# Weights loaded in groups, early turns with the next batch's keys, values and receptances behind the output product

**Trace summary.** One profiled execution on the slowest core, in us unless ns is written; L12 is line 12 of the kernel. 1 busy time (PEld: TensorE's weight loads), 2 busy tenths in 40 slices (PEclk: granted clock), 3 DMA queues, 4 the chain that ended last, 5 costly groups with the idle time before them and its releaser, 6 DMA issues. The chain is left out here.

```text
span 1510.5 us, 16980 instructions
## 1 busy us (share of the span) xinstructions
PE 1273.7 (84%) x6050; PEld 1020.7 (68%) x6050; DVE 980.1 (65%) x1486; ACT 739.0 (49%) x1120; POOL 682.6 (45%) x519
## 2 busy tenths in 40 slices
PE   3398779999999999999987677788989999899871
PEld 1276557777877777788756555576777787788661
DVE  6777773667667576665989787863765557353732
ACT  2363343473645547355645453644463554536550
POOL 5324543436243553633867465644337055143204
PEclk9699989999999999999999899998999999999986
DMA  5000033424334352432111002022434434333143
GB/s 162 14 15 1 14 91 104 161 67 154 116 101 122 106 161 79 150 96 91 53 35 42 1 0 84 8 91 94 153 99 140 137 111 143 126 103 100 63 146 101
DMA packets 98371, 137.27 MB, mean 91 GB/s; under 512 B 9000, under 2 KB 83752, under 8 KB 98280
## 3 DMA queue, kind: packets, MB, share of 16 engines
q1 hardware_dynamic: 87408, 119.93, 24.9%
q0 software_dynamic: 4256, 10.24, 2.5%
q10 hardware_dynamic: 6624, 6.03, 1.2%
HBM read 119.64 MB, written 16.54 MB: 90 GB/s over the span
## 5 line engine op out<-in xcount | busy, mean ns | idle before, releaser
L486 POOL TENSOR_TENSOR rstd<-varis,half_neg 128x4 f32<-128x4 f32 (+1 forms) x48 | 83.7, 1743 | 463.9 <-DVE varis L1780 278.5
L1351 PE MATMUL psum<-fwv,hid 128*128 128x256 f32 x1024 | 243.7, 384 | 12.6 <-ACT hid L807 12.5
L1351 PEld LDWEIGHTS psum<-fwv,hid 128*128 128x128 f32 x1024 | 196.2, 192 | 46.0 <-ACT hid L807 15.8
L1390 PEld LDWEIGHTS psum<-xst,ew 128*128 128x128 f32 x1472 | 180.0, 195 | 33.2 <-ACT xst L872 15.5
L1390 PE MATMUL psum<-xst,ew 128*128 128x128 f32 x1472 | 184.7, 280 | 17.5 <-ACT xst L872 11.0
L1398 PE MATMUL psum<-ew,hidt 128*128 128x256 f32 x736 | 169.6, 384 | 4.9 <-ACT hidt L878 4.9
L1398 PEld LDWEIGHTS psum<-ew,hidt 128*128 128x128 f32 x736 | 140.9, 192 | 30.0 <-ACT hidt L878 6.4
L1264 PE MATMUL psum<-ident,xhat 128*128 128x128 f32 x376 | 55.4, 296 | 90.2 <-POOL xhat L490 82.9
L591 POOL DMA_INDIRECT xs<-xf_rows,token_of_slot x46 | 62.1, 1351 | 121.1 <-PE psum L1378 108.5
L1282 PE MATMUL psum<-wo,dec 128*128 128x256 f32 x256 | 81.7, 489 | 41.7 <-ACT xn L753 23.0
L1264 PEld LDWEIGHTS psum<-ident,xhat 128*128 128x128 f32 x376 | 47.3, 153 | 98.8 <-issue 73.9
(11 more groups left out here) (220 smaller groups left out, 2795.2 us busy)
## 6 DMA issues: line engine op xcount, KB each, us to landing
ew<-in_w SPq DMA_DIRECT2D x92, 1024.0 KB, 5.0
rows_ring<-in_x SPq DMA_DIRECT2D x14, 512.0 KB, 5.1
out<-rows_ring SPq DMA_DIRECT2D x14, 512.0 KB, 7.7
ys_rows<-ys ACTq DMA_DIRECT2D x46, 128.0 KB
xf_rows<-ew SPq DMA_DIRECT2D x2, 1024.0 KB, 4.4
xf<-in_x SPq DMA_DIRECT2D x2, 512.0 KB, 4.8
space<-in_f_w_key SPq DMA_DIRECT2D x1, 1024.0 KB, 7.9
fwv<-in_f_w_value SPq DMA_DIRECT2D x1, 1024.0 KB, 10.7
```

What stands on the lines that cost most here:

```text
L486: pool.tensor_tensor(dst, src, half_neg[:, 0:src.shape[1]], ALU.pow).then_inc(done, 1)
L1351: last = nc.tensor.matmul(rows4[:, k, :], hid[:, j % NHID, k * P:(k + 1) * P], fwv[:, j, :], start=j == 0 and k % 2 == 0, stop=j == FC - 1 ...
L1390: last = nc.tensor.matmul(bank_e[:, j * P:(j + 1) * P], ew1[:, c, at:at + P], xst[:, c, :], start=c == 0, stop=c == DC - 1)
```

**Old kernel.**

| what | before |
|---|---|
| median of three runs | 1512.48 us |
| profiled execution, its time / its span | 1512.5 / 1510.5 us |
| TensorE matmul busy, whole span | 1273.7 us (84%) |
| VectorE / ScalarE / GpSimd busy | 980.1 / 739.0 / 682.6 us |
| 0 to 54 us: TensorE / VectorE busy | 14.28 / 40.70 us, clock 0.89 |
| 54 to 109 us: TensorE / VectorE busy | 46.16 / 39.88 us, clock 0.82 |
| 109 to 155 us | 41.18 / 31.07 us, clock 0.96 |
| 155 to 197 us | 27.25 / 26.95 us, clock 0.84 |
| 197 to 238 us | 33.38 / 28.10 us, clock 0.92 |
| 303 to 378 us | 71.01 / 50.64 us, clock 1.00 |
| output product and others of L1282: TensorE's idle time before them | 41.7 us, 23.0 of it put down to ScalarE's L753 |

**Reference program.**

```python
x = x + rwkv(_layernorm(x))          # batches of 512 x 256
x = x + experts(_layernorm(x))       # two of eight experts for each of 1,024 tokens
x = x + recurrence(_layernorm(x))
x = x + experts(_layernorm(x))
...
# rwkv:
xn = layer_norm(x, ln1_w, ln1_b)
lx = time_shift(xn)
k = (xn * time_mix_k + lx * (1.0 - time_mix_k)) @ w_key
v = (xn * time_mix_v + lx * (1.0 - time_mix_v)) @ w_value
r = (xn * time_mix_r + lx * (1.0 - time_mix_r)) @ w_recept
sr = jax.nn.sigmoid(r)
w = jnp.exp(time_decay)
out = wkv(w, time_first, k, v)       # a scan over the tokens
x = x + out * sr @ w_output
xn2 = layer_norm(x, ln2_w, ln2_b)
lx2 = time_shift(xn2)
fk = (xn2 * f_time_mix_k + lx2 * (1.0 - f_time_mix_k)) @ f_w_key
fr = (xn2 * f_time_mix_r + lx2 * (1.0 - f_time_mix_r)) @ f_w_recept
vk = jnp.square(jax.nn.relu(fk)) @ f_w_value
x = x + jax.nn.sigmoid(fr) * vk
```

**Patch.** Weights: x of batch 0 is loaded ahead of the vectors. Keys', values' and receptances' weights have a semaphore of their own, as have the channel keys and the gates; the splits of the latter two into parts are made on ScalarE and VectorE in turn -1, not in turn 0 on ScalarE and GpSimd. The logarithm on VectorE comes behind the first statistics.

Norms: `norm1` on GpSimd makes half of its powers (128x4) ahead of the scaled rows, and the other half in `keep1`. The experts' statistics are taken in two parts, and their power one turn earlier.

Early turns: on TensorE the keys and values of batch i+1 follow the output product, then come the middle transposes and the receptances; transposes of batch i+1 stand behind channel block 5; ScalarE takes the inverse ahead of the relus of blocks 6 and 7; VectorE has an order of its own. Later turns: the output product stands one channel block later (behind key block 6), and ScalarE's block 6 ahead of `root_of`.

```diff
+            load_x(0)
             sp.dma_start(vec[:], vecs).then_inc(consts_loaded, 16)
-            load_x(0)
...
+            for dst, src in ((wk, w_key), (wv, w_value), (wr, w_recept)):
+                load_weight(dst[:], src, kvr_loaded)
+            load_weight(fwk_whole, f_w_key, fk_loaded)
+            for n, src in enumerate((w_r_t, w_i_t)):
+                load_weight(gw_whole[:, n], src, gates_loaded)
+            for dst, src in ((wo, w_output), (fwr, f_w_recept), (fwv, f_w_value), (gwo, w_out_t)):
+                load_weight(dst[:], src, weights_loaded)
...
             def norm1(b):
...
-                power(rstd[0][:], varis[0][:], hat1.sem)
+                power(rstd[0][:, TC:2 * TC], varis[0][:, TC:2 * TC], hat1.sem)
...
             def keep1(b):
...
+                pool.wait_ge(hat1.sem, hat1.count(b, f"h{TC - 1}"))
+                power(rstd[0][:, 0:TC], varis[0][:, 0:TC], hat1.sem)
+                await_apart(pool, hat1.sem, hat1.count(b, "keep"))
                 scale_rows(y, rows_of(b), 0, 0, keep_y)
...
             def turn(i):
                 p = only_rec(i)
-                if i == 0:
-                    pool.wait_ge(split_his, 2)
-                    pool.tensor_tensor(fwk[1][:], fwk_whole, fwk[0][:].bitcast(F32), ALU.subtract).then_inc(split_los, 1)
-                    pool.tensor_tensor(gw[1][:], gw_whole, gw[0][:].bitcast(F32), ALU.subtract).then_inc(split_los, 1)
-                if i == NORM_TURN[0]:
-                    norm_power(0)
...
+                if i == NORM_TURN[0] - 1:
+                    norm_power(0)
```

ScalarE, early turns, end of `early_turn` (the whole weights' halving moved behind block 5):

```diff
+                    blocks(i - 1, (5,))
+                if i == 0:
+                    act.wait_ge(weights_loaded, 7 * 16)
+                    nc.scalar.mul(wo[:], wo[:], 0.5).then_inc(split_his, 1)
+                    nc.scalar.mul(fwv[:], fwv[:], 0.5).then_inc(split_his, 1)
+                if now:
                     nc.scalar.preload_act_table_set(LOG_EXP)
+                norm_in(i + 1)
                 if now:
                     inverse(i)
-                if next_:
-                    norm_in(i + 1)
+                if channel:
+                    blocks(i - 1, (6, 7))
+                if i < 0:
+                    act.wait_ge(fk_loaded, 16)
+                    nc.scalar.activation(fwk[0][:], fwk_whole, ACT.Copy).then_inc(split_his, 1)
+                    act.wait_ge(gates_loaded, 2 * 16)
+                    nc.scalar.activation(gw[0][:], gw_whole, ACT.Copy).then_inc(split_his, 1)
+                keys_out(i + 1)
+                values_out(i + 1)
                 if now:
                     norm_mid(i)
+                nc.scalar.preload_act_table_set(GELU_TANH)
+                receptances_out(i + 1)
```

TensorE, later and early turns:

```diff
             def later_turn(i):
...
-                value_columns(i)
+                if i - 1 not in EARLY:
+                    value_columns(i)
...
+                channel_key(i - 1, 6, last_rec(i))
+                channel_value(i - 1, 4)
                 if next_:
                     freed(ev1, i + 1, "e1")
                 outputs(i)
                 if c is not None:
                     tile_up(c, 0)
-                channel_key(i - 1, 6, last_rec(i))
-                channel_value(i - 1, 4)
+                channel_key(i - 1, 7, last_rec(i))
+                channel_value(i - 1, 5)
...
             def early_turn(i):
-                now, next_, channel = mixes(i), mixes(i + 1), mixes(i - 1)
-                if now:
-                    value_columns(i)
-                    recept_columns(i)
+                now, channel = mixes(i), mixes(i - 1)
                 if i == 1:
                     routing_products()
...
-                    for j in range(3, FC):
+                    for j in range(3, 6):
+                        channel_key(i - 1, j)
+                        channel_value(i - 1, j - 2)
+                freed(ev2, i - 1, "e1")
+                freed(fr_out, i - 1, "s")
+                transposes_in(i + 1)
+                if channel:
+                    for j in range(6, FC):
                         channel_key(i - 1, j)
                         channel_value(i - 1, j - 2)
                     channel_value(i - 1, FC - 2)
                     channel_value(i - 1, FC - 1)
-                freed(ev2, i - 1, "e1")
-                freed(fr_out, i - 1, "s")
-                if next_:
-                    transposes_in(i + 1)
                 if now:
                     freed(ev1, i + 1, "e1")
                     outputs(i)
-                if i == 1:
-                    slot_products()
-                if next_:
-                    keys(i + 1)
+                keys(i + 1)
+                value_columns(i + 1)
                 if now:
                     freed(zsum, i, "z")
                     transposes_mid(i)
+                recept_columns(i + 1)
+                if i == 1:
+                    slot_products()
```

VectorE, early turns (`weights_of` is cut into `weights_ahead`, its two scans, and `weights_behind`, the rest):

```diff
+            def early_turn(i):
+                now, channel = mixes(i), mixes(i - 1)
+                if i < 0:
+                    stats_in(0)
+                    dve.wait_ge(vec_made, 3)
+                    log_of_sigmoid()
+                    route_first()
+                if channel:
+                    mix_second(i - 1)
+                if now:
+                    weights_behind(i)
+                    stats_in(i + 1)
+                    sums(i)
+                    quotient(i)
+                if i == 1:
+                    route_second()
+                if i == 2:
+                    route_third()
+                    dve.wait_ge(split_los, 2)
+                    nc.vector.memset(rec_sets[0].xc[:, :, 0:3], 0.0).then_inc(cols_made, 1)
+                    experts_norm_first(0)
+                if now:
+                    gated(i)
+                mix_first(i + 1)
+                if now:
+                    residual_mid(i)
+                if channel:
+                    gated_values(i - 1)
+                    combine(i - 1)
+                if i < 0:
+                    split_weights(1, fwk[1], fwk_whole, fwk[0])
+                if i == 2:
+                    experts_norm(0)
+                weights_ahead(i + 1)
+                if i < 0:
+                    split_weights(2, gw[1], gw_whole, gw[0])
```

More of the change, by code:

```diff
@@ L270, in hybrid_kernel @@
         split_los = sem("split_los")
+        kvr_loaded = sem("kvr_loaded")
+        fk_loaded = sem("fk_loaded")
+        gates_loaded = sem("gates_loaded")
         weights_loaded = sem("weights_loaded")
@@ L279, in hybrid_kernel @@
         ln3 = steps("ln3", numbered("st", TC) + numbered("ag", TC) + ["neg", "v0"], B)
-        hat1 = steps("hat1", ["pow"] + numbered("h", TC), B)
+        hat1 = steps("hat1", ["pow"] + numbered("h", TC) + ["keep"], B)
         hat2 = steps("hat2", ["pow"] + numbered("h", TC), B)
@@ L382, in load_x, with load_weight @@
                 sp.dma_start(rows_of(b), x[b].rearrange("(c p) d -> p c d", p=P)).then_inc(x_loaded[b % 2], 16)
+            def load_weight(dst, src, loaded):
+                sp.dma_start(dst, src.rearrange("(c p) n -> p c n", p=P)).then_inc(loaded, 16)
+            load_x(0)
             sp.dma_start(vec[:], vecs).then_inc(consts_loaded, 16)
-            load_x(0)
             sp.dma_start(asg_i, expert_indices.rearrange("n k -> (n k)").partition_broadcast(E)).then_inc(idx_loaded, 16)
[L387 to L390, removed]
+            for dst, src in ((wk, w_key), (wv, w_value), (wr, w_recept)):
[5 more added lines that the diff above has]
+                load_weight(dst[:], src, weights_loaded)
             sp.dma_start(bias[:], bias_row.partition_broadcast(P)).then_inc(weights_loaded, 16)
@@ L506, in keep1 @@
                 await_step(pool, hat2, b - 1, f"h{TC - 1}")
-                await_apart(pool, hat1.sem, hat1.count(b, f"h{TC - 1}"))
+                pool.wait_ge(hat1.sem, hat1.count(b, f"h{TC - 1}"))
+                power(rstd[0][:, 0:TC], varis[0][:, 0:TC], hat1.sem)
+                await_apart(pool, hat1.sem, hat1.count(b, "keep"))
                 scale_rows(y, rows_of(b), 0, 0, keep_y)
@@ L642, in turn @@
                     residual(p)
+                if i == NORM_TURN[0] - 1:
+                    norm_power(0)
                 if mixes(i + 1):
                     if i == 1:
-                        pool.wait_ge(weights_loaded, 13 * 16)
+                        pool.wait_ge(weights_loaded, 7 * 16)
                     keep1(i + 1)
@@ L739, in _ @@
         def _(act):
-            act.wait_ge(consts_loaded, 16)
             LOG_EXP = "natural_log_exp_and_others"
@@ L743, in _ @@
             nc.scalar.preload_act_table_set(LOG_EXP)
+            act.wait_ge(consts_loaded, 16)
             nc.scalar.activation(decay[:], vec[:, COL["decay"]:COL["decay"] + DC], ACT.Exp).then_inc(vec_made, 1)
@@ L888, in rows_back, with blocks @@
                 act.dma_start(ys_rows[t * P:(t + 1) * P, :], ys[:]).then_inc(y_stored, 16)
+            def blocks(b, js):
+                for j in js:
```

(76 more changed lines are left out.)

**Effect.** Change in run time: -2.4%.

The changed kernel takes 1478.2 us (median of 4 runs, 1475.19 to 1478.74), the kernel before 1511.65 us in the same comparison. The ratio is 0.9764, 95% interval 0.9733 to 0.9794: 2.4% faster, 33.5 us by the medians. The profiled execution took 1475.19 us, its span is 1473.3 us, 37.2 us less than before. It is the fastest of the four by 2.5 us, which is most of the difference to the 33.5 us.

A forecast was written before the change was run, and what follows sets the result against it. In the first 210 us a chain through VectorE, GpSimd, TensorE and ScalarE was taken to set the pace, from 303 us TensorE, 95% busy. Savings 5 + 6 + 5 + 10 + 4 = 30 gave 1482 us, range 1466 to 1499.

The forecast's parts named there:

- Head, 5 us: Before turn 0: moving weight splits off GpSimd and taking statistics ahead of the logarithm saves about 5 us, VectorE's cost deducted.
- Early turns, 6 + 5 + 10 = 21 us: Turns 0, 1, 2: values fill TensorE's wait, receptances the mix; a turn takes 50 to 52 us, saving about 6, 5, 10.
- The 7 us for statistics and norm: In an early turn's 50 to 52 us: statistics and norm take 7 us, under keys and values.
- The last 7 us (copy and mix): In an early turn's 50 to 52 us: copy and mix take 7 us, with receptances filling the wait behind the mix.
- the products to carry an earlier start through to the end: From 303 us on TensorE is 95% busy, so time gained early was expected to last to the kernel's end.
- The 6 us wait for the first gathered rows in turn 3: In turn 3: this wait was expected to stay, at 6 us.
- Later turns, 4 us: Later turns: the output product one block later should remove about 4 of the 42 us it waited.
- The way to the other side, 1525 us: Nine later turns: later output product delays the middle norm 3.3 us each, early gain lost at the gather; slower 0.04.

The follow-up runs named there:

- the head alone: Kernel before with grouped loads, statistics ahead of the logarithm, and weight splits on ScalarE and VectorE in turn -1: 1504.77 us, ratio 0.9965.

**Why the time was right and its parts were not.**

**The main cause.** The output product one channel block later, in the turns from 3 on, makes the kernel faster. Alone on the kernel before it took 1479.7 us beside 1510.2; with it undone in the changed kernel the time was 1503.9 us. Before, in turns 3 to 8 and 13 to 15 the output product waited 2.73 to 3.50 us each time, 26.1 us in all: in seven of the nine for ScalarE, which had to copy the normed columns out of the PSUM banks that the product writes, and in two (2.73 and 3.50 us) for the operand that VectorE makes. In eight of the nine it then ran for 5.1 to 6.8 us instead of 3.62, at a fallen clock. With one block's key and value products in between, the waits are down to 0.4 us in all, and the product takes 3.62 to 3.72 us.

**Predicted: 1482 us, 1466 to 1499, faster by over 1% with 0.81.** Measured 1478.2 us, inside. The sum was 5 (head) + 6 + 5 + 10 (turns 0, 1, 2) + 4 (later turns) = 30 us, and 33.5 us were measured. Two of its terms were badly mis-sized, 21 us for the early turns that came to 1 to 5 us of the whole time, and 4 us for the later turns where 26 to 31 were found, and their errors cancelled. That the sum met the time is luck.

**Head, 5 us: the size was right, the reason in part.** With the head alone the kernel before saved 5.4 us. The forecast named two reasons: GpSimd's weight splits beside VectorE's mix of 10.41 us, and the place of the statistics. The mix did fall to 4.45 us once GpSimd no longer split weights beside it, but that was hardly on the path. The receptances of batch 0 were ready 4.1 us earlier since the mix, and with it the first key product, started 4.0 and 3.9 us earlier; the 24 products of keys, values and receptances then took TensorE 12.4 us, 12.6 before. On pairs like the split and the mix the Trainium skill, GPSIMD Engine Reference, 1. Specifications, says that GpSimd shares its SBUF interfaces with VectorE and collides with VectorE's instructions that have two SBUF inputs; by that rule the mix should be longer beside the splits, and 10.41 us against 4.45 agree.

**Early turns, 6 + 5 + 10 = 21 us: wrong, this is the step that failed first.** Between first channel products they saved 1.2 us (turn 0, beyond the head's 4.1), 0.4 us and 6.1 us. The 1.2 us are no gain of the new order: with the head alone turn 1's first channel product stood at 79.64 us, in the changed kernel at 80.06. The forecast put a turn at 31 us of channel products, 4 of output product, 7 of statistics and norm, 1 of transposes and 7 of copy and mix, 50 to 52 us, and turns 1 and 2 took 55.0 and 56.4. The 31 us of channel mixing were right to 0.3. The 7 us for statistics and norm were mis-sized. They took 10.3 us in turn 1, because VectorE's scans, put early into what looked like its idle time, ran beside GpSimd's scaled rows (5.20 us); with the scans put back the rows took 3.19 us and the stretch 8.3. They took 12.9 us in turn 2, because GpSimd's sixteen scatters, 157.52 to 178.13, still ended 4.5 us after the variances. The last 7 us (copy and mix) left out the slot products of turn 1, 3.92 us, which the change puts behind the receptances, so TensorE had 8.3 us of products there. In turn 0 the later start of the inverse, behind the copy of `xn`, took 0.9 us back. With the scans alone put back the changed kernel took 1470.7 us.

**Most of the early gain does not stay.** The forecast expected the products to carry an earlier start through to the end, since TensorE was 95% busy from 303 us on. That figure holds for 303 to 378 us; from 303 us to the end TensorE was busy 1051.4 of 1207.5 us, 87%. The 6 us wait for the first gathered rows in turn 3 was forecast to stay; it grew from 6.11 to 7.66 us, behind VectorE's rows of the experts, which took 4.89 us where they took 2.67 before. One of the eight took 2.55 us while GpSimd added a bias to batch rows (193.55 to 195.92 us), the others 0.40 to 0.49. With the later turns put back, head and early turns together were worth 6.3 us (1503.9 beside 1510.2). On top of the later turns' order they were worth less: the changed kernel reaches the channel mixing's receptance product of turn 3 9.2 us ahead of the kernel with the later order alone, but ends only 3.5 us ahead in the profiles and 1.5 us in the medians of separate comparisons (1478.2 and 1479.7). It loses 1.8 us in turn 3, 1.4 in turns 9 to 12 and 2.4 behind the same product of turn 16; why it loses the last two stays open.

**Later turns, 4 us: mis-sized by a factor of six or more.** The forecast knew that the output product had waited 42 us in all and gave the block 4 of them. No row of a later turn went into that. In turn 5 the wait was 2.84 us and a block of key and value products is 3.2 us long (398.85 to 402.05), so the wait had to vanish whole, and with it 1.79 us of slower matmuls. Turns 3 to 8 and 13 to 15 became 32.9 us shorter, and turns 9 to 12 6.3 us longer.

**The way to the other side, 1525 us by a later middle norm: the mechanism shows in turns without expert tiles.** Turns 9 to 11 have none between output product and middle transposes. In turn 9 TensorE's waits for GpSimd's scaled rows rose from 9.1 to 14.8 us and the turn from 74.4 to 78.9 us. With the later order undone it was back at 74.6 us, and turn 10 fell from 79.5 to 78.0. In turn 11 these waits did not grow (7.6 us before, 6.0 after). In the turns with tiles, 3 to 8 and 13 to 15, no such cost shows: they are 2.0 to 5.2 us shorter. The 1525 us do not follow from the forecast's own terms either: nine turns of 3.3 us are 30 us, and on top of its 1482 they give 1512, and without the 21 us of the early turns 1533.

**What to carry to other kernels.**

When a product waits for a copy that frees its bank, measure the wait in one turn and compare it with the length of the next independent piece of work: if the piece is longer, moving it ahead removes the whole wait, and where the clock falls behind the wait, that too; multiply by the turns. A waiting slot on VectorE is not free if GpSimd is doing work on the critical path at that time. And when the forecast of a large rearrangement comes out right, set it against the trace turn by turn before believing its reasons.

**What the runs showed of the hardware that was not expected.**

A wait of TensorE of 2.84 us, after 14.6 us of work without a gap at full clock, was followed by a mean granted clock of 0.67 over 5.25 us; sixteen matmuls took 5.41 us, where 3.62 is their time at 2.4 GHz. The same wait in the turn before left the clock at 1.00 and the sixteen matmuls at 3.72 us, and behind waits of 0.69 us sixteen such matmuls took 3.72 us too. It was alike with eight transposes: they took 1.94 us after a wait of 3.28 us in the changed kernel, 1.06 after one of 1.27 us with the scans put back, and 1.06 after one of 2.98 us in turn 1 of the kernel before. So here waits of about 3 us cost the clock most times and not every time. The Trainium skill, TensorE: Matmul & The Clock Gate, What's actually happening, tells of the same two levels and says that recent activity releases the throttle; by that rule a wait can cost more than its length, and the trace agrees.

GpSimd's four scaled rows of 128x256 took 2.17, 3.19, 5.20 or up to 9.23 us in these runs. In turn 1 the difference between 3.19 and 5.20 us was two scans of VectorE, shown by moving them alone. The delay falls on single instructions. Of the changed kernel's four rows of 5.20 us the first took 3.60 us and ended 0.2 us after VectorE's scans, and the other three 0.55 us each. The other way round, of the six instructions of VectorE's first mix before the change four took 0.75 us and two 5.00 and 2.83 us; each of these two ended 0.55 us after one of GpSimd's two weight splits (25.96 to 30.87 and 30.84 to 33.63 us).
